# Main product spread over the tile loop, setup products first, W_sess product in halves, adapters fetched by DMA

**Profiler page.** The page is one execution under the profiler, slowest core; times in us unless marked ns, Lnnn a source line. Parts: engine busy times, 40 slices in busy tenths (PEclk is TensorE's granted clock), DMA queues, the critical chain, the costliest instruction groups (busy, mean ns, idle before and its releaser), DMA issues.

```text
span 239.3 us, 3967 instructions
## 1 busy us (share of the span) xinstructions
PE 205.6 (86%) x960; PEld 133.0 (56%) x960; DVE 130.2 (54%) x323; ACT 82.7 (35%) x153; POOL 119.3 (50%) x228
## 2 busy tenths in 40 slices
PE   0467759999999999878898779999999789999994
PEld 0443514685755555455454445777774557676772
DVE  2389999556387766556665546547874412112121
ACT  0254712333234444344433344233141224243320
POOL 3047985257626355656566564237610566666300
PEclk9999999999999999999999999999999999999999
DMA  2889664337162433343233244345320576656512
GB/s 99 289 308 277 171 234 177 120 123 256 48 236 101 182 142 148 147 159 150 87 141 148 115 156 155 146 160 186 114 66 0 171 231 195 199 181 194 192 44 88
DMA packets 18348, 37.90 MB, mean 158 GB/s; under 512 B 3617, under 2 KB 5537, under 8 KB 18209
## 3 DMA queue, kind: packets, MB, share of 16 engines
q1 hardware_dynamic: 14524, 29.75, 34.4%
q0 software_dynamic: 3072, 7.87, 11.8%
q10 hardware_dynamic: 740, 0.15, 0.3%
HBM read 17.57 MB, written 6.55 MB: 101 GB/s over the span
## 4 chain that ended last, share of the span: by engine, by line
PE 56%; issue 13%; DVE 12%; POOLq 6%; DMA 5%; POOL 5%; ACT 1%; SPq 1%; DVEq 0%; ACTq 0%
PE ps L1159 17%; PE ps L943 8%; PE ps L1045 5%; PE ps L1053 4%; POOLq L413 4%; DMA x1s<-in_L_ffn_W 4%; PE ps L1141 3%; PE ps L1168 3%; PE ps L1081 2%; POOL az L414 2%; PE ps L1172 2%; PE ps L1092 2%; DVE f L624 2%; DMA az<-L_lo_dram,idxl 2%; DVE x1s L627 2%
## 5 line engine op out<-in xcount | busy, mean ns | idle before, releaser
L1045 PE MATMUL ps<-x_all,wbd 128*128 (+1 forms) x64 | 36.8, 661 | 1.5 <-POOL wbd L403 1.5
L544 ACT ACTIVATE gel<-ps,bsess 128x512 f32<-128x512 f32 x32 | 22.0, 687 | 39.3 <-PE ps L1045 39.2
L1159 PE MATMUL ps<-ATG,xT 128*128 128x512 f32 x144 | 35.0, 392 | 0.0
L624 DVE TENSOR_TENSOR x_all<-x_all,ps 128x512 f32 x16 | 10.7, 686 | 42.4 <-PE ps L1172 42.4
L1159 PEld LDWEIGHTS ps<-ATG,xT 128*128 128x128 f32 x144 | 27.0, 188 | 5.5
L414 POOL CAST az<-ATG 128x128 fp32r x64 | 20.7, 326 | 17.4 <-issue 16.8
L499 ACT ACTIVATE xT<-xT_all 128x1152 fp32r (+1 forms) x12 | 13.9, 1166 | 27.7 <-PE ps L1172 27.7
L393 POOL DMA_INDIRECT wsel<-in_L_cond_W_sess,idxw x16 | 16.4, 1024 | 13.2 <-POOL idxw L390 12.4
L430 POOL DMA_INDIRECT lz<-L_z_dram,idxl x16 | 15.9, 993 | 12.7 <-POOL idxl L427 10.3
L1081 PE MATMUL ps<-az,xT 128*128 128x256 f32 x64 | 14.7, 311 | 8.6 <-issue 5.3
L1092 PE MATMUL ps<-gel,W2bd 128*64 128x512 f32 x64 | 17.3, 617 | 2.9 <-DVE ATG L624 2.9
(11 more groups left out here) (203 smaller groups left out, 371.5 us busy)
## 6 DMA issues: line engine op xcount, KB each, us to landing
xT_all<-xT SPq DMA_DIRECT2D x16, 576.0 KB, 3.0
x_all<-in_x SPq DMA_DIRECT2D x4, 1024.0 KB, 6.8
x_all<-x1s SPq DMA_DIRECT2D x16, 256.0 KB, 2.3
out<-x_all SPq DMA_DIRECT2D x16, 256.0 KB, 2.6
x_all<-in_L_cond_base_weight SPq DMA_DIRECT2D x1, 1024.0 KB, 10.6
x_all<-in_L_cond_lora_A_w SPq DMA_DIRECT2D x1, 1024.0 KB, 7.0
L_hi_dram<-xT_all SPq DMA_DIRECT2D x4, 256.0 KB, 2.0
L_lo_dram<-xT_all SPq DMA_DIRECT2D x4, 256.0 KB, 2.4
```

Source lines behind the costliest of these rows:

```text
L544: nc.scalar.activation(gel[:, p, :], ps_hid[p][:, :], ACT.Gelu, bias=bsess[:, bass.ds(2 * n.tile(0) + p, 1)]).then_inc(s_gelu, 1)
L624: return nc.vector.tensor_tensor(o, a, bb_, op)
L1045: mm(ps_hid[p][:, :], wbd[:, n.par(0), 2 * p:2 * p + 2, :].rearrange("p a h -> p (a h)"), x_all[:, t, :], start=True, stop=True).then_inc( ...
L1159: mm(main_bank[u][:, :], operands[:, a * KC + j, :], ATG[:, c, j, :], start=j == 0 and a == c, stop=False)
```

**Old kernel.**

| | before |
|---|---|
| median of the runs | 243.32 us |
| the profiled execution's own time | 241.0 us |
| its span | 239.3 us |
| PE busy | 205.6 us (86%), 960 matmuls |
| DVE / ACT / POOL busy | 130.2 / 82.7 / 119.3 us |
| DMA | 37.90 MB, mean 158 GB/s |

**Reference program.**

```python
# layer 0: per-session projection, GELU, projection, masks; then an int4 FFN
h   = gelu(einsum('bct,bch->bht', x * cmask, W_sess[ids]) + b_sess[ids])   # C 32 -> 64
c   = (einsum('bht,hs->bst', h, W2) + b2) * tmask                          # 64 -> 32
x1  = x + (c.astype(f16) @ dequant_int4(qweight, qzeros, scales) + bias)   # 512 -> 512
# layer 1: base weight with LoRA, then W with a routed low-rank delta
y   = x1 @ Wb.T + bb + (x1 @ A_l[ids].T) @ B_l[ids].T                      # LoRA rank 16
H   = y @ W.T + b
z   = y @ A                                                                # rank 32
# every second row: logits from H[:, :8] and z @ LiMEs.T, each divided by its
# maximum over ALL rows; softmax, soft top-2 mask, normalised -> weights
out = x1 + H + ((z * (weights @ LiMEs)) @ Bmat) * 0.5
```

**Patch.** It touches nearly every engine's program; cut to its core it does this. G and then L are computed at the start (G_z and L_z interleaved with them), the adapters' transposes AT after them. The pipeline has no loops in registers any more and runs with three stages; x1 and the transposes are written in place (x_all, xT_all). Its slots 3 to 15 carry parts of the main product of tiles 0 to 4; the rest of the product stands behind the pipeline, interleaved with the routing's small matmuls, each tile in a bank of its own where banks come free; the delta (z) is a matmul and an add of its own per tile. The session product runs as two matmuls of 64 rows; the adapters of a tile are fetched by four DMAs from SyncE; L's hi and lo rows come in one gather.

```diff
-                mm(ps_hid[p][:, :], wbd[:, n.par(0), 2 * p:2 * p + 2, :].rearrange("p a h -> p (a h)"),
-                   x_all[:, t, :], start=True, stop=True).then_inc(s_hid, 1)
+                for p in range(2):
+                    half = slice(P // 2 * p, P // 2 * (p + 1))
+                    last = mm(ps_hid[p][:, :], wbd[half, t % 2, :, :].rearrange("p a h -> p (a h)"), x_all[half, t, :],
+                              start=True, stop=True)
+                last.then_inc(s_hid, 1)
...
-                for j in range(BT):
-                    a = pool.value_load(ids_i[0:1, 2, bass.ds(4 * t + j, 1)], min_val=0, max_val=NA - 1)
-                    last = nc.gpsimd.tensor_copy(
-                        azv[:, par, :, :, RK * j:RK * j + RK],
-                        ATG[:, :, :, bass.ds(a * RK, RK)].rearrange("p s k w -> p k s w"))
+            def fetch_az(t):
+                if t >= 2:
+                    sp.wait_ge(s_hz, t - 1)
+                for j in range(BT):
+                    a = sp.value_load(ids_i[0:1, 2, BT * t + j:BT * t + j + 1], min_val=0, max_val=NA - 1)
+                    sp.dma_start(az[:, t % 2, j:j + 1].rearrange("p j k s r -> p j (k s r)").bitcast(F32),
+                                 AT[:, bass.ds(a, 1)].rearrange("p a k s r -> p a (k s r)").bitcast(F32)).then_inc(s_az[t % 2], 16)
...
-                if n.on(2):
-                    sp.wait_ge(s_x1, n.tile(2, 1))
-                    sp.dma_start(x_all[:, n.tile(2), :], x1s[:, n.par(2), :]).then_inc(s_x1st[n.par(2)], 16)
-                if n.on(3):
-                    sp.wait_ge(s_hT, n.tile(3, 1))
-                    sp.dma_start(xT_all[:, n.tile(3), :, :].bitcast(F32), xT[:, n.par(3), :, :].bitcast(F32)).then_inc(s_xTst[n.par(3)], 16)
...
+            for j in range(KC):          # G before everything, G_z between its matmuls
+                pe.wait_ge(s_WTlo, j + 1)
+                pe.wait_ge(s_Wblo, j + 1)
+                ...
+                        last = mm(G_bank[k][:, :], Wbs[:, a, j, k * P:(k + 1) * P], WT[:, c, j, :], ...)
+                        if j > 0:
+                            small_one = G_z(i)
...
+            def main(t, first, n):       # parts first..first+n of the 14 matmuls of tile t
+                dst = main_bank[t][:, :]
+                for i in range(first, first + n):
+                    if i < NP:
+                        j, (a, c) = i // 3, pairs[i % 3]
+                        mm(dst, xT_all[:, t, a * KC + j, :], G[:, c, j, :], start=i == 0, stop=False, skip_group_check=True)
+                    else:
+                        if i == NP:
+                            pe.wait_ge(s_Lr[t % NW], 16 * (t // NW + 1))
+                        last = mm(dst, xT_all[:, t, NX - 1, :], L_rows[:, t % NW, i - NP, :], start=False, ...)
...
+            L(0, (s_Glo, 1)); hidden(0); L(1, (s_Glo, 2)); cond(0); L(2, (s_Glo, 4)); c_transposes(0)
+            hidden(1); L(3, (s_Llo, 2)); ffn(0); cond(1); A_transposes(0, (s_Llo, 3)) ...
+            for n in range(3, NT):
+                t, at = n // 3 - 1, 5 * (n % 3)
+                if n % 3 == 0 and t > 0:
+                    pe.wait_ge(s_evac, t)
+                hidden(n)
+                ffn(n - 1)
+                h_and_z(n - 2, (t, at, 2))     # 12 narrow matmuls, two main parts among them
+                cond(n)
+                main(t, at + 2, 1)
+                h_transpose(n - 2)
+                x1_transposes(n - 1)
+                main(t, at + 3, 1)
+                h_to_z(n - 2)
+                c_transposes(n)
+                if n % 3 != 2:
+                    main(t, at + 4, 1)
+            ...
+            main(6, 0, 8)                      # behind the pipeline, with the routing between
+            pe.wait_ge(s_rv, R_MAX)
+            mm(ps[6][0:2, 0:P], small[:, 0:2], ident[:, :], start=True, stop=True).then_inc(s_rp, 1)
+            main(6, 8, 6)
+            ...
+            def delta(t, after=None):
+                pe.wait_ge(s_zTs, t // 4 + 1)
+                if after is not None:
+                    pe.wait_ge(s_fin, finished[after])
+                mm(delta_bank[t][:, :], zT[:, t, :], Bstk[:, :], start=t < 7, stop=True, skip_group_check=True).then_inc(s_zmm, 1)
```

More of the change, by code:

```diff
@@ new lines, in adaln_ffn_program @@
+        q_i = wide[:, :].bitcast(I32)
+        q_nib = [gel[:, i, :].bitcast(I32) for i in range(2)]
+        qz_nib = gel[:, 1, :].bitcast(I32).rearrange("p (e m) -> p e m", e=8)
+        qz_i = hm2[:, 0, :].bitcast(I32)
+        zero16, scale16 = c16, cT16
+        W16_raw = W16[:, :, :].rearrange("p k d -> p (k d)").bitcast(F32)
+        fA = W16_raw[:, 0:KC * R32].rearrange("p (j r) -> p j r", j=KC)
+        li_raw = W16_raw[0:NE, KC * R32:(KC + 1) * R32]
+        b_raw = W16_raw[0:NS, 2 * KC * R32:2 * KC * R32 + HID]
@@ L143, in adaln_ffn_program @@
         zw = gel[:, 1, :].rearrange("p (t r) -> p t r", t=NT)
[L144 to L154, removed]
@@ L226, in adaln_ffn_program @@
[L226 to L240, removed]
+        FINISH = [7, 8, 9, 10, 11, 12, 0, 1, 2, 3, 4, 13, 5, 6, 14, 15]
@@ L306, in store_last_L @@
[L306 to L310, removed]
-            def two_L():
-                store_L_z()
-                store_L(0)
-                store_L(1)
-                sp.wait_ge(s_Bm_split, 1)
-                sp.dma_start(crow, row(b).to_broadcast([P, D])).then_inc(dma["crow_in"], 16)
-            run_phase_a(sp, stores, {2: two_L, 3: lambda: store_L(2),
-                                     4: store_last_L})
@@ L325, in _ @@
+            sp.wait_ge(s_Alo, KC)
+            fetch_az(0)
+            load_x("x4", 12, 16)
+            for t in range(1, NT):
+                fetch_az(t)
+            for t in FINISH:
+                sp.wait_ge(s_fin, finished[t])
+                sp.dma_start(out_rows[t * P:(t + 1) * P, :], x_all[:, t, :]).then_inc(s_out, 16)
+            for m in range(2):
+                sp.wait_ge(s_L_st[m], 16 * KC // 2)
             sp.wait_ge(s_out, 16 * NT)
@@ new lines, in _ @@
+            split_lB(0)
+            make_wbd(1)
+            band(hmask[:, :, :], [[-C, BT], [0, RK]], C)
+            pool.sem_inc(s_masks, 1)
+            for m in range(1, KC):
+                split_lB(m)
+            band(blk[:, :, :], [[-NE, NT], [0, NE]], NE)
+            band(rowsel[:, :], [[-1, 2]], 1, base=-3 * R32)
+            pool.sem_inc(s_masks, 1)
+            for n in range(1, NT + 1):
+                if n + 1 < NT:
+                    make_wbd(n + 1)
+                if 4 <= n + 3 < NT:
+                    gather_w(n + 3)
+                if n == 1:
+                    pool.wait_ge(s_Lz_st, 16)
+                gather_lz(n - 1)
+                if n == 2:
+                    for m in range(2):
+                        pool.wait_ge(s_L_st[m], 16 * KC // 2)
+                    pool.wait_ge(s_crowp, 1)
+                if n % 3 == 2 and n // 3 < NI:
+                    gather_L(n // 3)
@@ new lines, in z_copy @@
+            def z_copy(t):
+                act.wait_ge(s_l48, t + 1)
+                if t == 0:
+                    act.wait_ge(s_Rz, 1)
+                copy(zall[:, t, :], ps_z[:, ZW:ZW + NZ]).then_inc(s_zc, 1)
+            lB_hi(0)
+            for k in range(KC):
+                act.wait_ge(s_Gp, k + 1)
+                copy(G[:, 0, k, :], G_bank[k][:, :]).then_inc(s_Ghi, 1)
+            for m in range(1, KC):
+                lB_hi(m)
+            L_hi(0)
+            gelu(0)
+            L_hi(1)
@@ new lines, in _ @@
+            c_bias(0)
+            L_hi(2)
+            for n in range(1, NT + 2):
+                if n < NT:
+                    gelu(n)
+                if n == 1:
+                    L_hi(3)
+                if n - 1 < NT:
+                    f_copy(n - 1)
+                if n < NT:
+                    c_bias(n)
+                if n == 1:
+                    A_hi(0)
+                    A_hi(1)
+                    A_hi(2)
+                if n >= 2:
+                    hT_hi(n - 2)
+                if n - 1 < NT:
+                    x_hi(n - 1)
+                if n == 1:
+                    A_hi(3)
+                if n >= 2:
+                    z_copy(n - 2)
@@ new lines, in add_main @@
+            def add_main(t):
+                dve.wait_ge(s_main, t + 1)
+                tt(x_all[:, t, :], x_all[:, t, :], main_bank[t][:, :], ALU.add).then_inc(s_evac, 1)
+            G_z()
+            L_lo(0)
+            L_lo(1)
+            mask_c(0)
+            L_lo(2)
+            cT_copy(0)
+            bb_and_Bmat()
+            for n in range(1, NT + 2):
+                if n == 1:
+                    L_lo(3)
+                    L_z()
+                if n == 2:
+                    constant_z()
+                    constant_row()
+                if n >= 2:
+                    mask_h(n - 2)
+                if n - 1 < NT:
+                    f_bias_x1(n - 1)
+                if n < NT:
+                    mask_c(n)
+                if n == 1:
```

(187 more changed lines are left out.)

1049 lines of the change are left out of this document (397 added, 652 removed).

**Forecast.** TensorE was taken to bound the kernel almost throughout. Start 69 us, thirteen tiles at 6.8 reaching 157, then 4, 37, 5, 1 and 3 us gave a span of 207; forecast 208 us, range 197 to 221.

**After the run.** Change in run time: +3.8%.

| | before | after |
|---|---|---|
| median of the runs | 244.55 us | 253.51 us |
| ratio to before | 1 | 1.038 (95%: 1.029 to 1.046) |
| the profiled execution's own time | 241.0 us | 255.38 us |
| its span | 239.3 us | 253.4 us |
| granted TensorE clock, mean | 0.999 | 0.931 |

The kernel became slower by 3.8%. The traced execution of the changed kernel is one of its slower ones (its fast ones take 249.5 to 252.6 us, at a mean clock of 0.937 to 0.956) and that of the kernel before one of its quickest, so their spans lie 14.1 us apart where the medians lie 9.0. The clock of 0.999 is that of the one traced execution, too: in nineteen others of the kernel before, run beside the experiments, the mean granted clock was 0.968 to 0.993.

The account below looks back on a forecast made before the run.

Parts of the forecast that it names:

- gather and bank waits 1: Behind the tile loop: waits for the gather and for banks, put at 1 us of the span.
- The strongest way to a slower kernel: SyncE's queue in the loop: four register loads and four small DMAs a tile; 245 us only at over 9.5; slower 0.03.
- A slot of 6.8 us: One tile of the loop: 6.2 us of TensorE work, taken as 6.8 us with waits for ScalarE's and VectorE's mask steps.
- The fillers: Main-product matmuls moved under the loop, 61 of 224: 4.7 a tile, counted as 1.1 us of TensorE work.
- The loop's start at 69 us: Start: G and L fill TensorE from about 17 us; with tiles 0 to 2 and the constant row, steady loop from 69 us.
- Routing under the main product: Behind the loop: the routing of about 20 us lies under the main product.
- The session product down to about 1 us: W_sess product in the loop: 1.06 and 0.91 us a tile before; halves of 64 rows side by side, about 1 us.
- the change meant to remove the idle: Tile loop: 1.20 us of TensorE idle a tile, after GpSimd's adapter gathering, goes by taking GpSimd's adapter copies away.

**Why the prediction was wrong.**

The forecast was 208 us, 15% faster; measured was 253.51 us, 3.8% slower. **The main cause of the slowdown is one wait: every third slot of the tile loop began by waiting for VectorE's add of a finished main tile, and the idle let TensorE's granted clock fall. With that wait moved 2.3 us back, ahead of the first main matmul that needs the bank, and nothing else changed, the kernel took 238.88 us, 1.7% under the kernel before (ratio 0.983, 0.976 to 0.989).** By the traces the waits cost 7.3 us and the lower clock behind them 7.4 us. The step that failed is the term "gather and bank waits 1": it put the waits for banks at 1 us, behind the loop, none in it, and the clock at nothing.

That wait decides the sign, but it is not the whole miss. Cut at the starts of tiles 3 and 15, in us (the forecast's span of 207 with twelve slots of 6.8):

| | start | twelve slots | the rest |
|---|---|---|---|
| forecast | 69 | 81.6 | 56.4 |
| changed kernel | 83.8 | 104.7 | 64.9 |
| with the wait moved | 80.5 | 92.9 | 62.0 |

Point by point:

- *What could make it slower.* The strongest way to a slower kernel was sought in SyncE's register loads, at over 9.5 us a tile. In the loop TensorE never waited for the adapters; only the first tile's did cost, 2.8 us of idle. The wait for the add stands in the diff (a wait on the one bank ahead of the session product, at every third slot), and the forecast has no rival for it. It is what turned the sign.
- *A slot of 6.8 us.* The work of TensorE was put at 6.2 us and 0.6 us given to waits. Measured with the wait out of the way: 7.54 us on the mean; with the main matmuls taken out of the slots (the fillers, 4.67 a slot) 6.89 us. Of the missing 0.74 us, 0.44 us were c made in two passes, ScalarE's 0.70 us and then VectorE's 0.75 us, with the lo part of h queued behind: with c in one pass, the wait moved and L's stores put ahead of the loads of x, the slot took 7.10 us and the kernel 229.18 us. The fillers were counted as work of TensorE at their full 1.07 us; taking them out shortened the slot by 0.65 us. The loop's first slot began at the lower clock and took 9.9 us, 2.4 more than the others.
- *The clock* was not in the sum at all. In the traced execution of the kernel before it was 0.999, although slots had up to 1.2 us of idle; in nineteen others the mean was 0.968 to 0.993, and no trace shows where it fell. In the changed kernel TensorE worked 0.67 us in 2.5, and then ran at 1.2 GHz; so it went after three waits of four, for 3 to 7 us. The Trainium skill's page "TensorE: Matmul & The Clock Gate", section "HAM oscillation — how this bites in real kernels", describes waits between bursts of matmuls after which each burst starts throttled. This case's trace shows that pattern, with waits of 1.8 us, shorter than those in the example there.
- *The loop's start at 69 us.* It started at 83.8 us, and at 77.8 to 80.5 us in the runs with the add's wait moved. G and L had about the size given: 96 pairs of a wide and a narrow matmul at 0.345 us are 33 us, put at 32. What the forecast lacked is idle and the lower clock behind them. After L's last matmul, at 56.6 us, TensorE works 18.6 of the 27.2 us that are left, at a mean granted clock of 0.83. Of the 8.6 us of idle, 2.8 us are the wait for the first adapters and nearly 3 us came from L's store, which stood 11 us behind 2 MB of x; with L's stores first these fell to 0.4 us. Even so tile 3 came at 77.8 us at the earliest. A part is chance: the start's first matmuls of G ran at half pace in some traces and not in others, and L's first matmul began anywhere from 34.1 to 38.0 us.
- *Routing under the main product.* Right: with the wait moved, TensorE is busy 57.6 us of 62.0 at the full clock behind the start of tile 15, and in the changed kernel that stretch is 31 us shorter than before. It had been put at 56 us.
- *The session product down to about 1 us.* Right: its four pieces take 1.06 us together, before 1.97 us. The Trainium skill's page "TensorE: Matmul & The Clock Gate", section "Part 3: Packing small matmuls — row/col tiling", says that matmuls on different rows of the array run side by side; the trace agrees.

One sum would have stopped the forecast. TensorE was busy 205.6 us before, and with the wait moved it is busy 204.9 us: what the session product saves goes into more and narrower matmuls for G_z, L_z and h, and in part into the lower clock. So the change could win little but idle time. Before there were 239.3 - 205.6 = 33.7 us of it, 6.2 us of them ahead of the first matmul, and ahead of the product that takes the adapters, where the change meant to remove the idle, TensorE waited nine times, 8.6 us in all. A span of 207 us left 2 us of idle in all. With 205 us of work, 10 us ahead of the first matmul and 3 us behind the last, the span can hardly go under 218 us; by an estimate from the mean granted clock (0.971 over 235.4 us) some 7 us of that are the lower clock's. The best kernel here, with the wait moved, L's stores first and c in one pass, took 229.18 us.

**What to carry to other kernels.**

When work moves under a loop on the engine that bounds the kernel, sum that engine's busy time before and after first: the span can't go under it plus the unavoidable start. A wait for a bank belongs directly ahead of the instruction that writes the bank, not at the head of a step whose other work could run; here the misplaced wait was paid twice, once as idle and again at the lower clock. When two traces are compared for the worth of an edit, measure from the same piece of work in both: tile 3 at 80.4 and 80.5 us looked like no gain, while from L's first matmul on it was 43.7 us against 46.3 to 49.0.

**What the hardware showed that was not expected.**

- After idle stretches of some 1.8 us in one piece (0.67 us of work in 2.5 us) the granted clock fell to 1.2 GHz for 3 to 7 us, three times of four in the changed kernel and four times of four when only L's stores were moved. A loop with waits of at most 0.8 us and 86% busy stayed at the full clock. Length alone does not decide it: in the start, idle pieces of 0.8 and 0.9 us were followed by a fall at 20 us in two traces, and in two others by none. At the lower clock a slot of 7.64 us took up to 10.43 us.
- Ahead of the first change of level a trace can show the full clock and not have it: six wide matmuls of G took 2.90 us in two traces and 1.6 us in others, with a granted clock of 1.00 in the rows of all of them.
- A DMA whose source comes from a register costs SyncE 1.2 us each with the register's load, four in 4.6 us; in the loop it was covered.
- A wide (512 columns) and a narrow (64 columns) matmul in turn took 0.345 us a pair in the L product; wide ones alone take 0.229 us (12 in 2.74 us).
